# Recommendation tower with a three-layer interaction network: direct field loads, separated layers, and low parts by an accumulating DMA

**Trace summary.** The page is one execution under the profiler, slowest core; times in us unless marked ns, Lnnn a source line. Parts: engine busy times, 40 slices in busy tenths (PEclk is TensorE's granted clock), DMA queues, the critical chain, the costliest instruction groups (busy, mean ns, idle before and its releaser), DMA issues.

```text
span 336.3 us, 2749 instructions; the slowest of 8 cores (326.3 to 336.3 us)
## 1 busy us (share of the span) xinstructions
PE 273.9 (81%) x832; PEld 174.5 (52%) x832; DVE 225.2 (67%) x196; ACT 160.4 (48%) x190; POOL 234.8 (70%) x140
## 2 busy tenths in 40 slices
PE   0037582579699969998999799979996999999987
PEld 0012141245466635764576367645773667776765
DVE  0044260484898579968986799569964999868420
ACT  1041231072746354746464548444952587547323
POOL 5788463069697849886987598835893669987740
PEclk9999787588998879889988798888888888889699
DMA  5959979989469936994699459945995499500000
GB/s 132 257 78 233 235 166 187 160 210 269 119 139 218 254 114 138 201 273 126 135 208 259 131 133 211 246 126 123 196 241 155 122 213 215 146 2 0 0 1 0
DMA packets 37297, 53.59 MB, mean 159 GB/s; under 512 B 16641, under 2 KB 18322, under 8 KB 35746
## 3 DMA queue, kind: packets, MB, share of 16 engines
q1 hardware_dynamic: 34514, 49.68, 61.9%
q10 hardware_dynamic: 720, 3.22, 3.5%
q0 software_dynamic: 2048, 0.53, 1.7%
HBM read 23.26 MB, written 0.79 MB: 71 GB/s over the span
## 4 chain that ended last, share of the span: by engine, by line
DMA 37%; SPq 32%; PE 20%; POOL 4%; issue 4%; DVE 3%; ACT 0%; DVEq 0%
SPq L328 22%; DMA xrep<-source 15%; DMA source<-x_rows 12%; DMA x_rows<-emb 6%; SPq L276 4%; POOL emb L371 4%; PE psum L446 4%; PE psum L435 4%; PE psum L436 4%; DMA emb<-table,index_sb 4%; PE psum L429 2%; SPq L292 2%; SPq L283 2%; SPq L307 1%; PE psum L411 1%
## 5 line engine op out<-in xcount | busy, mean ns | idle before, releaser
L382 POOL TENSOR_TENSOR z_lo_P<-z_cut,z_hi 128x1024 fp32r<-128x1024 f32 x71 | 169.7, 2414 | 70.8 <-ACT z_hi L562 67.4
L562 ACT ACTIVATE z_hi<-z_cut 128x1024 fp32r<-128x1024 f32 x71 | 74.2, 1056 | 90.8 <-DVE z_cut L648 85.2
L648 DVE TENSOR_TENSOR z_cut<-xrep,psum 128x1024 f32<-128x1024 f32 x71 | 84.7, 1212 | 43.2 <-DMA xrep<-source 39.6
L435 PE MATMUL psum<-z_hi,w_hi 128*128 128x512 f32 x200 | 96.2, 481 | 16.8 <-ACT z_hi L562 16.8
L436 PE MATMUL psum<-z_hi,w_lo 128*128 128x512 f32 x200 | 86.3, 431 | 0.0
L371 POOL DMA_INDIRECT emb<-table,index_sb x64 | 64.5, 1009 | 14.8 <-issue 13.1
L429 PE MATMUL psum<-z_whole,w_full 128*128 128x512 f32 x112 | 65.1, 716 | 6.2 <-DVE z_whole L648 4.1
L435 PEld LDWEIGHTS psum<-z_hi,w_hi 128*128 128x128 f32 x200 | 42.8, 214 | 39.0 <-ACT z_hi L562 27.1
L446 PE MATMUL psum<-z_lo_P,w_hi 128*128 128x512 f32 x142 | 50.6, 441 | 0.2 <-POOL z_lo_P L382 0.2
L436 PEld LDWEIGHTS psum<-z_hi,w_lo 128*128 128x128 f32 x200 | 43.0, 215 | 12.9 <-issue 4.8
L562 ACT ACTIVATE z_hi<-psum 128x1024 fp32r<-128x1024 f32 x29 | 29.8, 1026 | 39.6 <-DVE psum L648 37.4
(11 more groups left out here) (36 smaller groups left out, 113.6 us busy)
## 6 DMA issues: line engine op xcount, KB each, us to landing
xrep<-source SPq DMA_DIRECT2D x112, 256.0 KB, 5.2
z<-x_rows SPq DMA_DIRECT2D x7, 1024.0 KB, 11.0
xrep<-x_rows SPq DMA_DIRECT2D x8, 512.0 KB, 11.4
source<-x_rows SPq DMA_DIRECT2D x14, 256.0 KB
x<-x_rows SPq DMA_DIRECT2D x8, 256.0 KB, 4.3
xrep<-w_cut ACTq DMA_DIRECT2D x1, 1920.0 KB, 12.0
emb<-table,index_sb POOLq DMA_INDIRECT x64, 6.4
z<-x_rows SPq DMA_DIRECT2D x4, 256.0 KB, 5.8
```

The source lines that it names most:

```text
L382: pool.tensor_tensor(z_lo["P"][:, slot(b, it, "P", LOW_RING["P"]), :, :], z_cut[:, slot(b, it, "P", CUT_RING), :, :], z_hi[:, slot(b, it, ...
L435: pe.matmul(acc, w_hi[:, w, m, :], z_hi[:, z, m, :], start=(first and m == 0), stop=False)
L562: act.activation(z_hi[:, slot(b, it, "DP", HIGH_RING), :, :], z, ACT.Copy).then_inc(hi_ready, 1)
L648: dve.tensor_tensor(z, xrep[:, n % 2, 2 * p:2 * p + 2, :], h.unsqueeze(1).broadcast_to([P, 2, TOK]), ALU.mult).then_inc(z_ready, 1)
```

**Starting point.**

| | before |
|---|---|
| time, median of 3 | 335.99 us (335.77 to 336.13) |
| span of the profiled execution, slowest core | 336.3 us |
| span of the eight cores | 326.3 to 336.3 us |
| TensorE busy | 273.9 us, 81% |
| VectorE / ScalarE / GpSimd busy | 225.2 / 160.4 / 234.8 us |
| DMA moved | 53.59 MB, 159 GB/s over the span |
| HBM read | 23.26 MB |

**Reference program.**

```python
e = stack([tbl_f[ids[:, f]] for f in range(32)], axis=1)        # (2048, 32, 16)
x0 = h = e
for i in range(3):                                               # 128 channels each
    z = (x0[:, :, None, :] * h[:, None, :, :]).reshape(B, F * G, E)
    y = relu(einsum('oc,bce->boe', W[i], z) + b[i][None, :, None])
    x_keep, h = (y[:, :64], y[:, 64:]) if i < 2 else (y, y)
    xs.append(x_keep)
h = concatenate([concatenate(xs, axis=1).sum(axis=2), dense_ctx], axis=1)
y = relu(relu(h @ W_top1 + b_top1) @ W_top2 + b_top2) @ W_top3
```

**Change tried.** Items are now all eight of layer 1 and then all eight of layer 2. All fields are loaded directly from DRAM. Two items of each middle and late step are of the new kind A: ScalarE writes the rounded high part and its negative, and a DMA issued by GpSimd adds the product in SBUF to the negative. There are two accumulators' worth of h for layer 1's output instead of layer 0's, the squares of the field tile go through PSUM, and weights are loaded without waiting for the ids, with the descriptors' last dimension limited, and cut in two halves.

```diff
-ITEMS = ([(1, 0), (1, 1), (1, 2)] + [x for p in range(5) for x in ((2, p), (1, p + 3))]
-         + [(2, 5), (2, 6), (2, 7)])
+ITEMS = [(1, p) for p in range(PAIRS)] + [(2, p) for p in range(PAIRS)]
...
-KIND_FIRST = "FFPDFDDPPDDDPDDP"
-KIND_MIDDLE = "FFPDPFPDPPPDFPPD"
-KIND_LATE = "PFPPFPPDPPDPFPPD"
-KIND_LAST = "FFPPFPDPPDDPFPPD"
+KIND_FIRST = "FFPDPFPD" + "PDPFPDPF"
+KIND_MIDDLE = "PDAFPDPF" + "PDAFPDPF"
+KIND_LATE = "PDAPFPDP" + "PDAPPDPF"
+KIND_LAST = "PDPFPDPF" + "PDPPDPPF"
...
-LOW_RING = {"D": 1, "P": 4}
+LOW_RING = {"D": 1, "P": 3, "A": 2}
-PE_LOW_AFTER = {"D": 1, "P": 2}
+PE_LOW_AFTER = {"A": 4, "D": 1, "P": 2}
-ACT_LAYER2 = 4
-ACT_X4 = 7
-ACT_LAYER1 = 17
-ACT_LAYER0 = [12] + [11] * (STEPS - 1)
-DVE_Z0 = [8] + [10] * (STEPS - 1)
-PE_LAYER0 = [8] + [9] * (STEPS - 1)
-GATHER_AT = (0, 0, 4, 6, 6, 8, 13, 13)
-WARM = 2
-PE_TOP1 = 1
+ACT_LAYER2 = 3
+ACT_SQ = 0
+ACT_X4 = 1
+ACT_LAYER0 = 9
+ACT_LAYER1 = 12
+DVE_SQ = 1
+DVE_Z0 = 3
+PE_LAYER0 = 5
+GATHER_AT = (1, 3, 5, 7, 9, 11, 13, 15)
+WARM = 6
+PE_TOP1 = 10
...
-        h0 = [psum[:, 3, :], psum[:, 4, :]]
-        h1 = psum[:, 5, :]
+        h0 = psum[:, 3, :]
+        h1 = [psum[:, 4, :], psum[:, 5, :]]
...
             def load_rep(n, g):
 
+                if n >= 2:
+                    sp.wait_ge(z_ready, items_until(n - 1, ITEMS.index((2, 2 * g + 1))))
                 for half in range(2):
                     first = half * KT + 4 * g
                     fields = x_rows[n, first:first + 4, :].rearrange("(o k) t -> o (k t)", o=1)
...
-            def copy_rep(n, g):
-
-                sp.wait_ge(source_loaded, 32 * n)
...
             store_x(0)
             load_x4(0)
-            load_z0_tile(0, 0)
...
-            load_rep(0, 1)
+            for j in range(KT0 - 1):
+                load_z0_tile(0, j)
+            for g in range(KT // 4):
+                load_rep(0, g)
             store_x(1)
-            load_rep(0, 2)
             load_x4(1)
-            load_source(1)
             load_z0(1)
-            load_rep(0, 3)
-
-            sp.wait_ge(w_lo_ready, 1)
+
+            sp.wait_ge(w_lo_ready, 2)
             sp.wait_ge(w0_summed, 1)
             for b in range(BLOCKS - 1):
-                ahead = b + 2 < BLOCKS
-                copy_rep(b + 1, 0)
-                if ahead:
+                if b == 0:
+                    for g in range(KT // 4):
+                        load_rep(1, g)
+                if b + 2 < BLOCKS:
                     store_x(b + 2)
-                copy_rep(b + 1, 1)
-                if ahead:
                     load_x4(b + 2)
                     load_z0(b + 2)
-                copy_rep(b + 1, 2)
-                copy_rep(b + 1, 3)
-                if ahead:
-                    load_source(b + 2)
+                if b:
+                    for g in range(KT // 4):
+                        load_rep(b + 1, g)
...
+            def add_part(b, it):
+
+                pool.wait_ge(neg_ready, items_until(b, it, "A"))
+                at = slot(b, it, "A", LOW_RING["A"])
+                pool.dma_start(z_lo["A"][:, at, :, :].rearrange("p m t -> p (m t)"),
+                               z_cut[:, slot(b, it, "AP", CUT_RING), :, :].rearrange("p m t -> p (m t)"),
+                               accum_op=ALU.add).then_inc(lo_added[at], 16)
...
+                if KIND[b][it] == "A":
+                    last = freed(b, it, "A", LOW_RING["A"])
+                    if last:
+                        act.wait_ge(lo_used["A"], items_until(*last, "A"))
+                    act.activation(z_lo["A"][:, slot(b, it, "A", LOW_RING["A"]), :, :], z, ACT.Copy, scale=-1.0
+                                   ).then_inc(neg_ready, 1)
...
-            act.wait_ge(ids_loaded, 16)
             act.dma_start(bias_sb[:, :], bias).then_inc(bias_loaded, 16)
-            act.dma_start(w0_sb[:, :, :], w0a).then_inc(w0_loaded, 16)
-            act.dma_start(w0b_sb, w0b).then_inc(w0_loaded, 16)
-            act.dma_start(w_staged, w_cut).then_inc(w_loaded, 16)
-            act.dma_start(w_full[:, :, :, :], w_whole).then_inc(w_loaded, 16)
+            act.dma_start(w0_sb[:, :, :], w0a, max_dma_last_dim=1280).then_inc(w0_loaded, 16)
+            act.dma_start(w0b_sb, w0b, max_dma_last_dim=1024).then_inc(w0_loaded, 16)
+            act.dma_start(w_staged, w_cut, max_dma_last_dim=1024).then_inc(w_loaded, 16)
+            act.dma_start(w_full[:, :, :, :], w_whole, max_dma_last_dim=1024).then_inc(w_whole_loaded, 16)
```

More of the change, by code:

```diff
@@ L83 @@
 WHOLE = tuple(it for it in ALL if any(of_kind(b, it, "F") for b in range(STEPS)))
-CUT = tuple(it for it in ALL if any(of_kind(b, it, "DP") for b in range(STEPS)))
+CUT = tuple(it for it in ALL if any(of_kind(b, it, "DPA") for b in range(STEPS)))
 WHOLE_RING = 3
@@ L138, in build @@
         x4 = sb("x4", [P, TOK])
-        source = sb("source", [P, 2, TOK])
         xrep = sb("xrep", [P, 2, KT, TOK])
         z0 = sb("z0", [P, KT0 - 1, TOK])
-        zsq = sb("zsq", [P, TOK])
         zsq_cut = sb("zsq_cut", [P, TOK], F32R)
@@ L148, in build @@
         z_hi = sb("z_hi", [P, HIGH_RING, 2, TOK], F32R)
-        z_lo = {k: sb(f"z_lo_{k}", [P, LOW_RING[k], 2, TOK], F32R) for k in "DP"}
+        z_lo = {k: sb(f"z_lo_{k}", [P, LOW_RING[k], 2, TOK], F32R) for k in "ADP"}
         y01 = sb("y01", [P, 2, TOK])
@@ L159, in build @@
         n_cut = len(CUT) * 2 * CROSS
+        w_parts = (slice(0, len(CUT) // 2), slice(len(CUT) // 2, len(CUT)))
         w_staged = odd[:, 0:n_cut].rearrange("p (i m c) -> p i m c", m=2, c=CROSS)
@@ L185, in build @@
                                                         sem("top_loaded"))
+        w_whole_loaded = sem("w_whole_loaded")
         w0_summed, w_hi_ready, w_lo_ready = sem("w0_summed"), sem("w_hi_ready"), sem("w_lo_ready")
@@ L188, in build @@
         x_stored = [sem(f"x_stored_{n}") for n in range(BLOCKS)]
-        x4_loaded, source_loaded = sem("x4_loaded"), sem("source_loaded")
+        x4_loaded = sem("x4_loaded")
         z0_loaded = [sem(f"z0_loaded_{j}") for j in range(KT0 - 1)]
@@ L194, in build @@
         rep_loaded = [sem(f"rep_loaded_{g}") for g in range(KT // 4)]
-        rep_copied = [sem(f"rep_copied_{g}") for g in range(KT // 4)]
         z_ready, hi_ready, hi_used = sem("z_ready"), sem("hi_ready"), sem("hi_used")
-        lo_ready = {k: sem(f"lo_ready_{k}") for k in "DP"}
-        lo_used = {k: sem(f"lo_used_{k}") for k in "DP"}
+        lo_ready = {k: sem(f"lo_ready_{k}") for k in "ADP"}
+        lo_used = {k: sem(f"lo_used_{k}") for k in "ADP"}
         l0_done = sem("l0_done")
+        neg_ready = sem("neg_ready")
+        lo_added = [sem(f"lo_added_{i}") for i in range(LOW_RING["A"])]
         h0_ready, h1_ready = sem("h0_ready"), sem("h1_ready")
@@ L211, in wait, with items_until @@
                 eng.wait_ge(semaphore, value)
-        def items_until(b, it, kinds="FDP"):
+        def items_until(b, it, kinds="AFDP"):
             return sum(of_kind(s, j, kinds) for s in range(b + 1) for j in ALL if s < b or j <= it)
@@ L224, in freed, with low_made, sq_bank @@
             return order[-1 - ring] if len(order) > ring else None
+        def low_made(eng, b, it):
+            kind = KIND[b][it]
+            if kind == "A":
+                n = items_until(b, it, "A") - 1
+                eng.wait_ge(lo_added[n % LOW_RING["A"]], 16 * (n // LOW_RING["A"] + 1))
+            else:
+                eng.wait_ge(lo_ready[kind], items_until(b, it, kind))
         def x4_bank(n):
-            return acc0 if n else h1
+            return acc0 if n else h1[0]
+        def sq_bank(n):
+            return acc0 if n else h1[1]
         def lagged(b, at, lag, kind):
@@ L239, in last_pass @@
             high = [(it, 0, "", it) for it in items]
-            low = [(it + PE_LOW_AFTER[KIND[b][it]], 1, KIND[b][it], it) for it in items if of_kind(b, it, "DP")]
+            low = [(it + PE_LOW_AFTER[KIND[b][it]], 1, KIND[b][it], it) for it in items if of_kind(b, it, "ADP")]
             _, is_low, _, it = max(high + low)
@@ L280, in load_x4 @@
                 sp.wait_ge(x_stored[n], 32)
-                wait(sp, zsq_ready, n)
+                wait(sp, x4_ready, n)
                 sp.dma_start(x4[:, :], x_rows[n, 0:FIELDS, :].unsqueeze(1).broadcast_to([FIELDS, PER, TOK])
@@ L298, in load_z0_tile, with load_rep @@
                 sp.dma_start(z0[:, j, :], shifted).then_inc(z0_loaded[j], 16)
-            def load_source(n):
+            def load_rep(n, g):
                 if n >= 2:
[L303 to L311, removed]
+                    sp.wait_ge(z_ready, items_until(n - 1, ITEMS.index((2, 2 * g + 1))))
                 for half in range(2):
@@ L382, in low_part @@
                 pool.tensor_tensor(z_lo["P"][:, slot(b, it, "P", LOW_RING["P"]), :, :],
-                                   z_cut[:, slot(b, it, "P", CUT_RING), :, :],
-                                   z_hi[:, slot(b, it, "DP", HIGH_RING), :, :].bitcast(F32),
+                                   z_cut[:, slot(b, it, "AP", CUT_RING), :, :],
```

(104 more changed lines are left out.)

19 lines of the change are left out of this document (6 added, 13 removed).

**Forecast.** The prediction took the transfer chain, not TensorE, to bound the kernel before, with transfers nearly as long as TensorE's work after the change. Its sum was 336.0 - 5.5 (steps) - 2 (start) = 328.5 us, 80% range 314 to 345.

**After the run.** The kernel now needs 9.1% more time.

The changed kernel takes 365.31 us (median of 4, 364.25 to 365.66) beside 335.88 us for the kernel before in the same runs: ratio 1.0907, 95% interval 1.086 to 1.0955. It is slower. Some executions run slower because one half of the chip falls behind, and in the runs of the kernel before that stand beside three of the experiments (median 339.35 us) this was so every time, so those three are compared by their times and not by their ratios.

The account below looks back on a forecast made before the run.

Parts of the forecast that it names:

- 1.0 MB more: Accumulating transfers in a step's 6.6 MB, beside 4.2 MB of fields and 1.4 MB of other loads; 31 us or more.
- the way to the other side: Accumulating transfer lands late: 1 to 2 us of stall twice a step over seven steps, about 345 us; slower 0.34.
- the likeliest case: Whole kernel: 336.0 - 5.5 - 2 = 328.5 us, with faster given 0.6.
- Direct loads: Middle steps: eight loads replace sixteen copies and two source loads; period 33.6 to 32.5 us, 5.5 us over some five steps.
- TensorE's own work: Middle steps: busy 27.53 of 30 us, so about 30.9 us a step, allowing a gain of 2.7 us a step.
- The rate of the stretch with mixed, small and large transfers: Loads there moved 201 GB/s at share 0.95; at about 212 GB/s a step's 6.6 MB takes 31 us or more.
- The start: Weights no longer wait for ids and block 0's fields come before block 1's other loads: about 2 us gained.
- neither GpSimd (23.5 us less busy) nor ScalarE bounds: Each step GpSimd drops two subtractions of 2.41 us and ScalarE takes two passes of 1.06 us; neither bounds.
- the transfer chain: Kernel before, shares of span: 22% sync engine issuing sixteen copies a step, 15% the copies, 12% the source load; not TensorE.

**Why the prediction was wrong.**

**The main cause: the accumulating transfer's latency, mis-sized.** The prediction counted these transfers as 1.0 MB more for the DMA engines in its sum, and named their late landing only as the way to the other side, 1 to 2 us twice a step. The runs show it as the main cause of the slowdown: with only these 14 transfers turned back into GpSimd subtractions the changed kernel took 334.99 us beside 334.08 before, so they account for 0.084 of the ratio's 0.091. A transfer landed 14.1 us (median) after its issue, where the prediction's nearest row, a field load of the same size, had 11.4 us; the last one, issued when the loads were over, took 4.7 us. TensorE asked for the result four items later and stood about 6 us once a step (36.2 us in all), and steps were 36.9 us apart, 31.1 us without the transfers. Asking two items later, with one more slot for products, gave back 11.2 us with the same transfers (354.16 us in place of 365.31); TensorE's wait for them fell to 18.9 us. How the 19.2 us that are left over the kernel without transfers divide between this wait and the share of the engines is not shown.

The step that failed is the one that set the likeliest case, in which the late landing was put at nothing. By the prediction's own rows it was 11.4 us against the 8.4 us that TensorE grants: 3.0 us, twice a step over seven steps 42 us, and 328.5 + 42 = 370.5 us, beside the 365.31 us measured. Even at its own 1 to 2 us the way to the other side comes to 14 to 28 us, 342 to 356 us, where it was given as about 345. The 3.0 us twice come near the total by luck in part, as the runs show one wait of 6 us a step, not two.

The Trainium skill, "DMA: Bandwidth & Descriptors", section "Queues, rings and completion order", says that each DMA engine takes turns between the queues that have work, packet by packet. By this rule a transfer issued by GpSimd shares the engines with whatever the sync engine has queued; the trace agrees in direction, 4.7 us alone and 14.1 us beside the field loads. The same page, "Anatomy of one DMA — SWDGE (gpsimd) path", fits about 2.0 us plus bytes over 436 GB/s; for 512 KB that is an estimate of 3.2 us. The trace has 4.7 us with the field loads over and 14.1 us beside them, and the measurement decides.

**Direct loads: right way, far too small.** The prediction said that sixteen copies and their issue chain bound a step, that TensorE's own work allowed 2.7 us a step, and that transfers of 6.6 MB at 212 GB/s would take most of it back, a gain of 5.5 us over five steps. Direct loads alone in the kernel before took 304.98 us beside 334.08, ratio 0.9175: about 28 us. The steps went from 34.3 to 30.6 us. Half of the gain lies ahead of these steps: the product of block 3's shifted fields, one mark a block, came at 111.45 us in place of 127.16, and the sum had nothing for that. The rate of the stretch with mixed, small and large transfers wasn't a ceiling: this kernel moved 232 GB/s between 60 and 90 us. TensorE's own work wasn't the cap that the prediction took it for, either: its 27.53 of 30 us were at a mean granted clock of 0.84, and with direct loads the clock was 0.90 to 1.00 from 90 us on. Much of that difference came with the chip and not with the loads, as the kernel before ran on the same chip at mostly 0.91 to 0.95 over its whole span, beside 0.862 to 0.909 in the profile that the prediction read. The engine that filled up was VectorE, which the prediction didn't price, though it was busy 27.73 of 30 us before: with direct loads it was busy 30.00 of 30 us from 90 to 120 us and from 150 to 240 us.

**The start: wrong sign.** The prediction gave 2 us for earlier weights and for all of block 0's fields going first, with no row for either. In the changed kernel the store and small loads of the next block stand behind 4 MB of fields in one queue, and ScalarE, which was asked for that block's squares at item 0, ahead of everything else in the step, stood for them 31.5 us in three places. Mending the order alone gave 9.75 us (355.56 us); with the transfers gone too it gave 7.2 us (334.99 to 327.79 us). So the two causes nearly add up.

**What the prediction left out: the separated layers.** It counted the items of a step and found them equal. With all layer 1 items first, a new block's sixteen field tiles are asked for in eight items, in the old order over thirteen. Without transfers and with the mended order the kernel took 327.79 us, 22.8 us more than direct loads in the old order; from 100 us on its VectorE waited for fields 18.7 us in 17 places, where the old order with direct loads has no such wait. Leaving out the later field loads gave 18.8 us and steps of 28.8 us in place of 31.95. That the fields' arrival, or their traffic, sets these steps is shown; that the old order escapes it by spreading the demand is argued from the waits, since that order was not run without its loads. And it explains the smaller part: the steps are 31.95 against 30.6 us, 5.4 us from block 3 to block 7. The rest lies mostly ahead of block 3. Its mark is at 110.25 us in the one and 111.45 in the other, but the new order has it seven items earlier in the step; at 2.0 us an item that is an estimate of 12.8 us of delay. What causes it stays open: the kernels differ as well in the places of the gathers, the kinds of the items, the cutting of the weights and the squares, and moving the squares and layer 0 later in the first step made it 3.2 us worse.

**Right:** that neither GpSimd (23.5 us less busy) nor ScalarE bounds the changed kernel, and that the chain before was the transfer chain.

**What to carry to other kernels.**

A transfer that makes an operand in the middle of a pipeline is priced by the time from issue to landing in the stretch where it will run, beside the loads that it meets there (here 14.1 us, and 4.7 us for the same bytes with the loads over), and that time must fit into what the consumer grants. Where a row says that it doesn't fit, the difference is a term of the sum and not a risk. An engine that takes its work in the order of the program turns one early-placed request for a late load into a stall of all that follows, so the place of a request in the program and of its load in the queue are one decision. When a change bundles several edits, try the edit that removes the bottleneck alone: here it was worth 8%, and the bundle lost 9%.

**What the hardware showed that was not expected.**

A VectorE operation with two inputs in SBUF took as long as GpSimd was subtracting. In the kernel before with direct loads alone, VectorE's list and GpSimd's list of the same stretch (start, us, engine, line):

```profile
177.91 5.99 DVE L619 SCALAR_TENSOR_TENSOR zsq_cut<-zsq,bias_sb,zsq_cut 128x512 fp32r<-128x512 f32 x1
```

```profile
176.33 7.01 POOL L381 TENSOR_TENSOR z_lo_P<-z_cut,z_hi 128x1024 fp32r<-128x1024 f32 x3
```

The operation ends 0.56 us after GpSimd's three subtractions do. In the changed kernel the same squares come through PSUM and all eight took 751 or 752 ns. The Trainium skill, "SBUF — State Buffer", section "Who interferes with whom", says that VectorE with two SBUF inputs contends with a GpSimd instruction that reads SBUF; the trace agrees, 744 ns to 6.0 us from SBUF and 0.75 us from PSUM.

The granted clock moved with the waits: on one chip, the changed kernel with only the order of its loads mended had 0.889 to 0.906 on its cores, the one with only the transfers taken away 0.924 to 0.947. In the changed kernel, 170 to 185 us, busy 14.82 of 15 us, was granted 1.00, full speed at 2.4 GHz; 185 to 200 us, in which TensorE stood 6.45 us for a transfer, 0.77, so partly at 1.2 GHz. So part of what a wait costs may come through the clock of the matmuls around it; no run holds the clock fixed, and how much stays open. The clock also differs from chip to chip: the kernel before had 0.862 to 0.909 on the cores of its profile and mostly 0.91 to 0.95 on the chip of these two runs, and its time was within 2 us of the same.
